# Two graph layers on one core: each layer's weight moved behind the sum over edges, and sorted places found as a maximum

**Profile.** How to read it: one execution, slowest core, us unless ns; L and a number is a source line. 1 busy time by engine, 2 the same in 40 slices (tenths; PEclk the granted TensorE clock), 3 DMA queues, 4 the chain that set the end, 5 groups by cost and what they waited for, 6 DMA issues and landing times.

```text
span 2845.9 us, 38972 instructions
## 1 busy us (share of the span) xinstructions
PE 2422.7 (85%) x7439; PEld 1055.5 (37%) x7439; DVE 2277.2 (80%) x4586; ACT 556.6 (20%) x1926; POOL 1928.0 (68%) x2014
## 2 busy tenths in 40 slices
PE   5899999958998899998998887888888888888886
PEld 2377777723333333333333332222222222222222
DVE  7799999947788788888878876777777777877776
ACT  2366666611111111111111111000000000000000
POOL 1035655667777777777777765777777777777775
PEclk9899999979999999999999998999999999999999
DMA  4211111047777888887777775777777777777776
GB/s 127 86 51 43 43 42 35 25 119 238 239 243 242 243 248 243 242 242 241 242 243 242 246 233 175 232 230 229 229 229 229 234 232 231 230 229 229 229 231 188
DMA packets 201168, 553.80 MB, mean 195 GB/s; under 512 B 41583, under 2 KB 44612, under 8 KB 201122
## 3 DMA queue, kind: packets, MB, share of 16 engines
q0 software_dynamic: 146272, 457.16, 54.5%
q1 hardware_dynamic: 40810, 70.49, 7.7%
q10 hardware_dynamic: 14040, 25.61, 2.4%
HBM read 499.04 MB, written 54.07 MB: 194 GB/s over the span
## 4 chain that ended last, share of the span: by engine, by line
PE 36%; issue 23%; DVE 16%; POOL 13%; DMA 8%; DVEq 2%; ACT 1%; POOLq 0%; ACTq 0%; SPq 0%
PE bank L814 27%; POOL row_ring L592 12%; DMA row_ring<-support,staged_index 7%; PE bank L652 6%; DVE work L1105 3%; DVE acc L1113 2%; PE bank L770 2%; DVE acc L914 2%; POOL sorted_units L570 1%; DVE stats L884 1%; DVE work L1061 1%; DVE row_ring L1026 1%; DVE work L1055 1%; DVEq L1117 1%; DVE place L1030 1%
## 5 line engine op out<-in xcount | busy, mean ns | idle before, releaser
L592 POOL DMA_INDIRECT row_ring<-support,staged_index x1740 | 1665.8, 957 | 563.7 <-issue 496.4
L814 PE MATMUL bank<-row_ring,work 128*128 128x512 f32 x3480 | 1752.2, 619 | 313.2 <-DVE work L1105 152.5
L1113 DVE TENSOR_TENSOR acc<-bank,acc 128x512 f32 x1740 | 1202.7, 691 | 451.9 <-PE bank L814 398.8
L814 PEld LDWEIGHTS bank<-row_ring,work 128*128 128x128 f32 x3480 | 581.4, 190 | 1423.7 <-DVE work L1105 754.1
L1105 DVE TENSOR_SCALAR work<-iota,local_row,weight 128x128 f32<-128x128 f32 x1752 | 646.1, 370 | 1.2 <-issue 1.1
L1369 ACT COPY staged_index<-row_index 128x3 int32 (+1 forms) x584 | 111.8, 192 | 1731.4 <-PE bank L814 1725.2
L652 PE MATMUL bank<-wt,hidt 128*128 128x512 f32 (+1 forms) x784 | 392.0, 615 | 1.1 <-ACT hidt L1218 0.9
L570 POOL DMA_INDIRECT sorted_units<-unit_out,dest_now x221 | 232.9, 1054 | 193.4 <-ACT dest_now L1321 130.7
L1331 ACT ACTIVATE work<-work,row_ring 125x52 f32<-125x52 f32 x850 | 203.7, 324 | 97.9 <-DVE work L1055 97.8
L652 PEld LDWEIGHTS bank<-wt,hidt 128*128 128x128 f32 (+1 forms) x784 | 151.3, 199 | 175.2 <-issue 173.4
L770 PE MATMUL bank<-work 125*128 125x104 f32 x1700 | 205.9, 276 | 5.2 <-ACT work L1331 3.7
(11 more groups left out here) (119 smaller groups left out, 664.4 us busy)
## 6 DMA issues: line engine op xcount, KB each, us to landing
row_ring<-support,staged_index POOLq DMA_INDIRECT x1740, 3.8
xin<-in_x SPq DMA_DIRECT2D x96, 256.0 KB, 2.8
support<-sup ACTq DMA_DIRECT2D x96, 256.0 KB, 3.5
x<-xin SPq DMA_DIRECT2D x48, 256.0 KB, 3.7
xin<-x SPq DMA_DIRECT2D x48, 256.0 KB, 4.2
out<-xin SPq DMA_DIRECT2D x48, 256.0 KB, 3.9
sorted_units<-unit_out,dest_now POOLq DMA_INDIRECT x221
sorted_units<-zeros SPq DMA_DIRECT2D x3, 612.5 KB, 10.7
```

The source lines that it names most:

```text
L592: g.indirect_dma_start(rows[j][:], None, support[ly.n], bass.IndirectOffsetOnAxis(ap=staged_index[:, j:j + 1], axis=0))\
L814: mm(bank[4 + j % 4][:], sel[:, j, :], rows[j][:], start=True, stop=True).then_inc(ly.summed, 1)
L1113: v.tensor_tensor(at, bank[4 + j % 4][:], at, ALU.add).then_inc(ly.added, 1)
```

**Old kernel.**

| | before |
|---|---|
| median of 3 runs | 2847.52 us (2845.12 to 2849.73) |
| span of the profiled execution | 2845.9 us |
| PE busy | 2422.7 us (85%) |
| DVE busy | 2277.2 us (80%) |
| POOL busy | 1928.0 us (68%) |
| ACT busy | 556.6 us (20%) |
| sorting stage with the counting ahead of it, up to the first gather | 0 to 606 us |
| layer 0's spread stage, first gather to the next layer's first | 606 to 1728 us |
| layer 1's spread stage, first gather to the end | 1728 to 2846 us |

**Task.**

```python
h = jnp.maximum(_layernorm(x, axis=-1), 0.0)
agg = segment_sum(h[dst] * edge_weight[:, None], src, num_segments=6250)
x = x + jnp.einsum('nd,od->no', agg, L0_gnn_weight)

h = jnp.maximum(_layernorm(x, axis=-1), 0.0)
support = h @ L1_gnn_weight
out = segment_sum(support[dst] * edge_weight[:, None], src, num_segments=6250)
x = x + relu(out)
```

**Modification.** By linearity, a layer's weight may stand ahead of the sum over edges or behind it. The kernel before multiplies before the gather, so that it gathers rows of `support`; the kernel after gathers rows of the normalised `hidden` and multiplies each finished tile of the sum. In the sorting stage layer 0's layernorm stays, and its 49 transposes and products leave. In the spread stage of each layer ScalarE copies a finished sum out of `acc` (and in layer 0 clears `acc`), TensorE transposes it, ScalarE copies the transpose, TensorE multiplies by that layer's weight, and VectorE reads the product from PSUM. So layer 0's spread stage has layer 0's products in place of layer 1's, and layer 1's spread stage has products that it did not have.

Each edge's rank: the matrix `before` gets 16384 on its diagonal, so that in the rank matmul an edge's own tile stands above all others. One maximum over the tiles, read from PSUM, takes the place of the multiply and the sum.

```diff
+OWN = 16384
+            g.affine_select(out=before[:], in_=before[:], compare_op=ALU.not_equal, fill=float(OWN), base=0,
+                            pattern=[[1, EP]], channel_multiplier=-1).then_inc(constants, 1)
...
             def rank(b, h, gr):
...
-                v.tensor_tensor(ranked[no][:], bank[4 + no][0:EP, 0:GC * TILES].rearrange("p (k t) -> p k t", k=GC),
-                                onehot[:, bass.ds(group * GC * TILES, GC * TILES)]
-                                .rearrange("p (k t) -> p k t", k=GC), ALU.mult).then_inc(ranked_done, 1)
-                dve.wait_ge(ranked_done, group + 1)
-                v.tensor_reduce(place[:, gr * GC:(gr + 1) * GC], ranked[no][:], AX.X, ALU.add).then_inc(placed, 1)
+                v.tensor_reduce(place[:, gr * GC:(gr + 1) * GC],
+                                bank[4 + no][0:EP, 0:GC * TILES].rearrange("p (k t) -> p k t", k=GC), AX.X, ALU.max)\
+                    .then_inc(placed, 1)
...
-                    for i in range(BT):
-                        if SLOT_GROUP[i] == gr and not last:
-                            slot(b * BT + (EARLY + i), i)
...
-                    g.indirect_dma_start(rows[j][:], None, support[ly.n],
+                    g.indirect_dma_start(rows[j][:], None, hidden_dram[ly.n],
...
+            def turn_tile(ly, t, j):
+                pe.wait_ge(ly.taken, t + 1)
...
+                    last = nc.tensor.transpose(bank[j][:, q * P:(q + 1) * P], agg[j][:, q * P:(q + 1) * P], ident[:])
+                last.then_inc(ly.turned, 1)
...
+                            for i in range(SPAN):
                                 at = k * SPAN + i
+                                if now and i == TURN_AT:
+                                    turn_tile(ly, t, 1 - k)
                                 chunk(ly, it * BODY + at, at % U, it * (BODY // U) + at // U)
...
+                                if past and i in PART_AT:
+                                    product_part(ly, t - 1, k, PART_AT.index(i))
                     spans(pe, body)
...
+                    turn_tile(ly, TILES - 2, 1)
+                    product(ly, TILES - 2, 1)
+                    turn_tile(ly, TILES - 1, 0)
+                    product(ly, TILES - 1, 0)
...
+            def take(ly, t, j, count):
...
+                wait_alone(act, ly.added, count)
+                a.copy(agg[j][:], tile_acc(t, P)).then_inc(ly.taken, 1)
+                if ly is layer[0]:
+                    wait_alone(act, ly.taken, t + 1)
+                    a.copy(tile_acc(t, P).rearrange("p (z w) -> p z w", z=KB), bcast(zeros[:, 0:P], 1, KB))\
+                        .then_inc(acc_zeroed, 1)
...
-                v.scalar_tensor_tensor(out=xin[j][0:n, :], in0=tile_acc(t, n), scalar=0.0, in1=xin[j][0:n, :],
+                dve.wait_ge(layer[1].product, t + 1)
+                v.scalar_tensor_tensor(out=xin[j][0:n, :], in0=bank[2 + j][0:n, :], scalar=0.0, in1=xin[j][0:n, :],
                                        op0=ALU.max, op1=ALU.add).then_inc(fin_ready, 1)
...
-                            if i == USE_AT:
-                                dve.wait_ge(ly.added, it * BODY + (at + 1))
-                                use(t, 1 - k, it + (k - 1))
-                            if i == USE_AT + 2:
-                                use_more(t, 1 - k)
+                            if i == SUM_AT:
+                                use(t, k, it - 1)
+                            if i == SCALE_AT:
+                                use_more(t, k)
...
-                            if j == TAIL - H - 1:
-                                dve.wait_ge(ly.added, SPREAD_CHUNKS - H)
-                                use(TILES - 2, 1, BODIES - 1)
...
+                    for t in range(TILES - 3, TILES):
+                        use(t, t % 2, t // 2)
+                        use_more(t, t % 2)
```

More of the change, by code:

```diff
@@ L76 @@
 USE_AT = 11
-PART_AT = (3, 7, 11, 15)
+TURN_AT = 17
+PART_AT = (5, 7, 9, 11)
+SUM_AT = 14
+SCALE_AT = 17
 TAIL_PART_AT = (1, 2, 3, 4)
@@ L95 @@
 assert EP * BC // UNIT + TILES <= 2048
+assert BLOCK_UNITS * UNIT < OWN and OWN % (P * UNIT) == 0
 assert BODY % U == 0 and SPAN == 6 * H and PARTS == 4 and 2 * BODIES + 1 == TILES and SPREAD_CHUNKS <= CHUNKS
@@ L115, in build_gnn @@
         table = nc.dram_tensor("sorted_units", [TABLE_ROWS, UROW], F32).ap()
-        support = [nc.dram_tensor(f"support{n}", [NODES, D], F32).ap() for n in range(2)]
+        hidden_dram = [nc.dram_tensor(f"hidden{n}", [NODES, D], F32).ap() for n in range(2)]
         x1_dram = nc.dram_tensor("x1", [NODES, D], F32).ap()
@@ L169, in build_gnn @@
         hidt = [sb(f"hidt{j}", [P, D], F32) for j in range(2)]
-        sup = [sb(f"sup{j}", [P, D], F32) for j in range(2)]
+        agg = [sb(f"agg{j}", [P, D], F32) for j in range(2)]
         stats = sb("stats", [P, 4, 6], F32)
@@ L288, in __init__ @@
                 self.x1_ready = sem(f"x1_ready{n}")
-                self.x1_stored = [sem(f"x1_stored{n}{j}") for j in range(4)]
+                self.x1_stored = [sem(f"x1_stored{n}{j}") for j in range(2)]
                 self.stats_done = sem(f"stats_done{n}")
@@ L295, in __init__ @@
                 self.hid_ready = sem(f"hid_ready{n}")
[L296 to L300, removed]
+                self.hid_stored = [sem(f"hid_stored{n}{j}") for j in range(2)]
         class Layer:
@@ L311, in __init__ @@
                 self.added = sem(f"added{n}")
-        dense = [Dense(0), Dense(1)]
+                self.taken = sem(f"taken{n}")
+                self.turned = sem(f"turned{n}")
+                self.hidt_ready = sem(f"hidt_ready{n}")
+                self.product = sem(f"product{n}")
+                self.used = norm[1].x1_ready if n == 0 else fin_ready
+        norm = [Norm(0), Norm(1)]
+        fin_ready = sem("fin_ready")
         layer = [Layer(0), Layer(1)]
         acc_zeroed = sem("acc_zeroed")
-        fin_loaded = [sem(f"fin_loaded{j}") for j in range(4)]
-        fin_ready = sem("fin_ready")
-        fin_stored = [sem(f"fin_stored{j}") for j in range(4)]
+        fin_loaded = [sem(f"fin_loaded{j}") for j in range(2)]
+        fin_stored = [sem(f"fin_stored{j}") for j in range(2)]
         FILLS = 14
-        CONSTANTS = 17
+        CONSTANTS = 18
         def wait_alone(eng, signal, value):
@@ L403, in _ @@
                 sp.dma_start(flat[q].rearrange("p (z w) -> p z w", z=ZR), zeros_wide).then_inc(table_zeroed, 16)
-            for t in range(4, COUNTING + 5):
-                load(t, t % 4, P)
+            for t in range(COUNTING + 1):
+                step(t, t % 4)
             sp.wait_ge(group_count_ready, 1)
@@ L415, in _ @@
                 .then_inc(col_count_in, 16)
-            for t in range(COUNTING + 5, EARLY + 2):
-                load(t, t % 4, P)
+            for t in range(COUNTING + 1, EARLY - 2):
+                step(t, t % 4)
             sp.wait_ge(dest_steps, 6)
@@ L424, in _ @@
             sp.dma_start(chunk_tile[:], chunk_tile_dram).then_inc(chunk_tile_in, 16)
-            with sp.Fori(EARLY // 4, TILES // 4 - 1) as it:
+            with sp.Fori(EARLY // 4 - 1, TILES // 4 - 2) as it:
                 for j in range(4):
[L428 to L431, removed]
+                    step(it * 4 + (j + 2), (j + 2) % 4)
+            for t in range(TILES - 7, TILES):
+                step(t, t % 4)
             sp.wait_ge(scattered[0], 16 * UCOLS * -(-BLOCKS // 2))
@@ L441, in _, with finish_tiles @@
                 sp.wait_ge(table_ready[half], 3)
[L443 to L457, removed]
+            def finish_tiles(in_turn):
+                d = norm[1]
                 def load_x(t, j, uses):
                     if not isinstance(uses, int) or uses:
-                        wait_alone(sp, d.hid_ready, t - 1)
                         wait_alone(sp, d.x1_stored[j], uses * 16)
@@ L485, in store_out, with tiles_in_turn @@
                     sp.dma_start(tile_rows(out, t, rows_of(t)), xin[j][0:rows_of(t), :]).then_inc(fin_stored[j], 16)
-                tiles_in_turn(load_x1, store_out)
+                in_turn(load_x1, store_out)
                 for j in range(2):
[L488 to L524, removed]
+                    sp.wait_ge(fin_stored[j], 16 * (TILES // 2 + 1 - j))
+            def tiles_in_turn(load, store):
+                load(0, 0, 0)
+                load(1, 1, 0)
+                with sp.Fori(0, TILES // 2 - 1) as it:
+                    for j in range(2):
+                        store(it * 2 + j, j)
+                        load(it * 2 + (j + 2), j, it + 1)
+                store(TILES - 3, 0)
+                load(TILES - 1, 0, TILES // 2)
+                store(TILES - 2, 1)
+                store(TILES - 1, 0)
+            finish_tiles(tiles_in_turn)
         @block.gpsimd
@@ L613, in gather_loop @@
                     part(chunks // U, h)
[L615 to L619, removed]
             def spread():
@@ L689, in _ @@
                 count_block(b, last=(b == BLOCKS - 1))
```

(143 more changed lines are left out.)

193 lines of the change are left out of this document (60 added, 133 removed).

**Outcome.** The edit saved 2.5% of the run time.

The kernel after takes 2773.55 us (median of 4 runs, 2771.23 to 2778.07) against 2846.97 us before: a ratio of 0.9752, 95% interval 0.9740 to 0.9764. The profiled execution took 2774.41 us, with a span of 2772.6 us.

A forecast was written before the change was run, and what follows sets the result against it. VectorE was to limit the sort and GpSimd's gathers the spread stages. Savings of 56 and 8 us less costs of 10 and 5 us gave 49 us less: 2798 us, range 2778 to 2822 us.

The forecast's parts named there:

- VectorE is left as the limit of the sort, and loses one operation per group: Sort: products leave TensorE (92.6 us in 300 us), VectorE becomes the limit and loses 0.661 us per group.
- 56 us for the operation and 8 us for idle time: Sort: 85 groups without the 0.661 us operation save 56 us; less VectorE idling for TensorE saves some 8 us.
- the loops over chunks at no change: Spread stages of both layers: GpSimd's gathers set the pace at 1.26 us per chunk, so added or exchanged products cost nothing.
- 15 us for the layer ends: After the last chunks: about 10 us added at the kernel's end and about 5 us between the layers.
- The strongest rival, TensorE at half its clock through the sort: Sort: TensorE's clock halves from 0.96, groups take about 7 us for 5.2, ending near 2990 us; chance of slower 0.05.

**Why the prediction missed its range though its direction was right.**

The main cause of the 73 us is the sort, the part before the first gather, which went from 606.0 to 535.7 us. Both parts of the change made it: with the maximum alone in the kernel before the sort gained 33.2 us, with the products moved alone 7.8 us. The two loops over chunks gave another 17.4 us, and the two layer ends took 14.4 us back. The forecast was 49 us, with 64 from the sort, nothing from the loops and 15 lost at the layer ends. Most of the miss is the loops, which it put at nothing; the sort gave 6.3 us more than forecast, and without the loops' gain the time would have been inside the range.

- **"VectorE is left as the limit of the sort, and loses one operation per group": right for the pace, not for the end.** Before, TensorE and VectorE were both 93% busy. With the maximum alone in the kernel before, TensorE was busy 258 of 260 us and the sort gained only 33.2 us; with the products moved alone, VectorE was busy 95% and the sort gained 7.8 us. Together it gained 70.3 us. Neither part could have paid in full without the other. What the prediction did not name in the sort is GpSimd: after the change its scatters ran without a wait from 281 us to 526 us, and the first gather had to wait for the last of them. They did not set the pace, since with one scatter in thirteen left out the sort's blocks (five groups of edges, 17 blocks in all) became no shorter: 21.5 us for 20.8 on average, and 20.6 us in both kernels at the same granted clock of 0.92.
- **56 us for the operation and 8 us for idle time: near, in part by luck.** The products moved alone brought 7.8 us. Put on top of them, the maximum brought 62.5 us, 4.3 us per block. The multiply that left and the wait behind it are 3.5 us of that. Two small conversions of the places (the edges' ranks), which ran beside GpSimd's copy that clears the one-hots (871 and 1094 ns before, 292 and 191 ns after, 419 and 1681 ns with the multiply and the sum put back), give 1.5 us more per block, and the two VectorE instructions that build the permutation's operands, on which part of the copies now fall, take 0.6 us back (5 times 100 and 27 ns). At the end of the sort some 10 us are lost again: GpSimd's last scatter now ends 32.4 us after VectorE's last operation, where with the multiply and the sum put back it ended 22.9 us after it. A scatter took 1.23 us on average from 170 to 470 us, while VectorE worked, and 0.96 us behind VectorE's end. The prediction took durations from the rows without asking which of them were stretched by a neighbour.
- **The step that failed: the loops over chunks at no change.** That the products would cost nothing inside layer 1's loop was right, and layer 0 was to exchange one product for another; so the forecast put 0 us on both loops. They got 6.3 and 11.1 us shorter, and 17.4 us is most of the 24 us by which the sum fell short. GpSimd set their pace before and after, as said, with the same 265 us of idle time between gathers; but a gather's own time was taken as fixed. Before, the instruction that adds x to a finished tile read two large operands from SBUF, and a gather that started under it took up to 1.4 us in place of 0.95: in layer 1, 45 of 47 such took over 0.96 us. After, one operand is in PSUM, and 2 of 26 did, none over 1 us. With the sum alone read from SBUF again in the kernel after, layer 0's loop went from 1089.1 to 1094.6 us, layer 1's from 1088.9 to 1091.0 us. So the operand is the cause in layer 0. In layer 1 it is worth 2.1 us; the other 9.0 us come because, with the sum in SBUF again, only 20 of 46 such instructions in the new loop met a gather's start, and the 11 gathers held there lost 2.1 us together where 45 had lost 11.0 us. Moving the instruction by three whole chunks in the kernel before did not do that: the loop took 1101.3 us, and 46 of 47 still met one. What in the new loop shifts them stays open.
- **15 us for the layer ends: right in sum by luck, wrong in split.** Between the layers 7.5 us were added for 5, at the end 6.9 us for 10. Between the layers the wait that ends last is not the product, done at 1641.5 us, but the load of the last tile's x, issued late and waited for until 1646.8 us.
- **The strongest rival, TensorE at half its clock through the sort, came true in part.** The granted clock fell from 0.96 to 0.88. A block at 0.78 took 23.0 us where one at 0.92 took 20.6 us (the two rows below, kernel after), and two of the sixteen intervals between blocks were that long. VectorE, busy 20.1 us in each of the two, set the pace of the shorter ones.

```profile
249.50:272.50 23.00, 20.27 (x155) 19.61 (x153) 20.12 (x35) 14.26 (x57) 18.56 (x17) 0.78 0.16 48
272.50:293.10 20.60, 17.46 (x159) 16.86 (x158) 20.08 (x36) 14.36 (x57) 13.67 (x12) 0.92 0.19 53
```

**What to carry to other kernels.**

Where two engines are both over 90% busy, relieving one pays only in part; take from both in one change and judge the sum: here 7.8 and 33.2 us alone, 70.3 us together. Then look at the third engine: here GpSimd, 57% busy in the sort before, ended the sort after. When GpSimd's gathers set the pace, look at the gathers' spread of durations, not at their median: what stretches the few long ones is another engine's instruction, and it can be given another operand. And before a term is taken from a mean, look whether its instruction is held up by a neighbour that the change will move.

**What the runs showed of the hardware.**

- VectorE instructions with two 128x512 operands in SBUF held up a GpSimd gather that started while they ran: 45 of 47 in layer 1 before, to at most 1.4 us from 0.95; with one operand in PSUM, 2 of 26. Of the gathers that started 0.04 to 0.54 us into such an instruction all 93 were held, and each ended 0.81 to 0.83 us after it; a gather that had started before the instruction took at most 1.01 us. The gather reads its list of rows (`staged_index`) from SBUF. The Trainium skill, page "SBUF — State Buffer", section "Who interferes with whom", states that a VectorE instruction with two SBUF inputs contends with a GpSimd instruction that reads SBUF; the trace agrees. The same section reports that `tensor_tensor` did not stall DMAs issued from GpSimd; for the indirect gather the trace shows otherwise (`tensor_tensor` of x and sum, both in SBUF: 22 of 26 gathers long), and the measurement decides.
- The other way round, beside GpSimd's copy of 1.21 us a 125x50 conversion on VectorE took 1.57 us, which took 0.29 us on average where the copy fell elsewhere. The same section of the Trainium skill names copies and casts among what can contend with GpSimd; the trace agrees.
- In the sort's rows of four kernels TensorE's granted clock was 1.00 with TensorE 99% busy (the maximum alone), 0.96 with 93% (before), 0.88 with 86% (after) and 0.82 with 75% (the products moved alone). Each is a mean over the stretch of its two levels, 2.4 and 1.2 GHz.
